# One load of 40 KB rows issued as five loads of 8 KB rows, in a two-layer autoencoder

## What was changed

The load on ScalarE's queue is issued as five loads of 8 tiles each. Each of them has 128 rows of 8 KB, where the one load had 128 rows of 40 KB. All five count up the same semaphore, and TensorE waits for the sum of all of them, as before for the one. The constant of the wait becomes larger for the second half.

```diff
+LAST_LOADS = 5
...
                 for c in range(CHUNKS):
-                    pe.wait_ge(x_loaded[c], half * 16 + 16)
+                    pe.wait_ge(x_loaded[c], half * (16 * (LAST_LOADS if c == CHUNKS - 1 else 1)) + 16)
...
                     act.wait_ge(x_used, (half + 1) * CHUNKS)
-                    act.dma_start(x_sb[:, CUTS[-2] * HB:CUTS[-1] * HB],
-                                  x[half + 1, :, CUTS[-2] * HB:CUTS[-1] * HB]).then_inc(x_loaded[CHUNKS - 1], 16)
+                    wide = (CUTS[-1] - CUTS[-2]) * HB // LAST_LOADS
+                    for begin in range(CUTS[-2] * HB, CUTS[-1] * HB, wide):
+                        act.dma_start(x_sb[:, begin:begin + wide],
+                                      x[half + 1, :, begin:begin + wide]).then_inc(x_loaded[CHUNKS - 1], 16)
                 act.wait_ge(total_ready, half + 1)
```

## What the kernel has to compute

```python
VOCAB, DIM, BATCH = 10202, 32, 512
h = jax.nn.sigmoid(x @ w + b)        # (512, 10202) @ (10202, 32)
y_pred = jax.nn.sigmoid(h @ w.T)     # (512, 32) @ (32, 10202)
return y_pred
```

## The kernel as it stood

| | |
|---|---|
| time, median of 3 runs (lowest to highest) | 107.68 us (107.64 to 107.82) |
| the profiled execution's own time | 107.91 us |
| its span in the trace | 106.1 us |
| TensorE, busy | 61.9 us (58%) |
| ScalarE, busy | 39.3 us (37%) |
| DMA queue of SyncE (q1) | 1296 packets, 37.93 MB, 83.2% of 16 engines' span |
| DMA queue of ScalarE (q10) | 144 packets, 5.24 MB, 12.1% |
| HBM read, written | 22.28 MB, 20.89 MB, 407 GB/s over the span |
| chain that ended last, its largest shares | PE 32%, DMA 28%, ACT 18% |
| the load on ScalarE's queue, issue to landing | 20.3 us |

### Its profile

How to read it: one execution, slowest core, us unless ns; L and a number is a source line. 1 busy time by engine, 2 the same in 40 slices (tenths; PEclk the granted TensorE clock), 3 DMA queues, 4 the chain that set the end, 5 groups by cost and what they waited for, 6 DMA issues and landing times.

```text
span 106.1 us, 1163 instructions
## 1 busy us (share of the span) xinstructions
PE 61.9 (58%) x504; PEld 27.6 (26%) x504; DVE 3.9 (4%) x5; ACT 39.3 (37%) x44; POOL 2.1 (2%) x11
## 2 busy tenths in 40 slices
PE   0069001993009977999999999699999900000000
PEld 0069000451004523333333554333333300000000
DVE  0007400000000010000000000100000000000000
ACT  4000000000000005999999500199999990000000
POOL 5200000000000000000000000000000000000000
PEclk9999999999955699999999999999999995555555
DMA  2999969996999599959969998999989999998960
GB/s 66 425 498 494 479 262 494 494 479 262 485 494 494 247 494 494 494 247 494 485 262 461 492 400 369 446 492 415 400 364 441 449 439 442 495 415 385 431 292 15
DMA packets 1442, 43.21 MB, mean 407 GB/s; under 512 B 160, under 2 KB 160, under 8 KB 160
## 3 DMA queue, kind: packets, MB, share of 16 engines
q1 hardware_dynamic: 1296, 37.93, 83.2%
q10 hardware_dynamic: 144, 5.24, 12.1%
HBM read 22.28 MB, written 20.89 MB: 407 GB/s over the span
## 4 chain that ended last, share of the span: by engine, by line
PE 32%; DMA 28%; ACT 18%; ACTq 1%; DVE 1%; SPq 1%; issue 1%
DMA x_sb<-x 28%; ACT x_sb L188 17%; PE logits_ps L154 16%; PE logits_ps L137 15%; PE logits_ps L144 1%; ACT y_sb L188 1%; ACT h_sb L183 1%; ACTq L34 1%; DVE partial_sb L169 1%; SPq L90 0%; SPq L83 0%
## 5 line engine op out<-in xcount | busy, mean ns | idle before, releaser
L154 PE MATMUL logits_ps<-wT_sb,h_sb 32*128 32x512 f32 x160 | 33.9, 634 | 1.5 <-ACT h_sb L183 1.1
L137 PE MATMUL logits_ps<-x_sb,wb_sb 128*32 128x256 f32 x320 | 22.2, 444 | 14.4 <-DMA x_sb<-x 14.4
L188 ACT ACTIVATE y_sb<-logits_ps 128x1024 f32<-128x1024 f32 x20 | 18.4, 1133 | 1.2 <-PE logits_ps L154 1.2
L188 ACT ACTIVATE x_sb<-logits_ps 128x1024 f32<-128x1024 f32 x20 | 18.4, 1133 | 1.2 <-PE logits_ps L154 1.2
L137 PEld LDWEIGHTS logits_ps<-x_sb,wb_sb 128*32 128x32 f32 x320 | 11.3, 128 | 25.4 <-DMA x_sb<-x 15.3
L154 PEld LDWEIGHTS logits_ps<-wT_sb,h_sb 32*128 32x128 f32 x160 | 11.5, 183 | 23.0 <-ACT y_sb L188 10.3
L183 ACT ACTIVATE h_sb<-logits_ps,wb_sb 128x256 f32<-128x256 f32 x2 | 0.9, 474 | 43.7 <-PE logits_ps L144 43.7
L125 PE MATMUL logits_ps<-ident,wb_sb 128*128 128x128 f32 x20 | 4.5, 422 | 6.2 <-DMA wb_sb<-wb 6.2
L125 PEld LDWEIGHTS logits_ps<-ident,wb_sb 128*128 128x128 f32 x20 | 4.1, 228 | 6.2 <-issue 6.2
L164 DVE COPY wT_sb<-logits_ps 128x1024 f32<-128x1024 f32 (+1 forms) x3 | 3.0, 1042 | 8.7 <-PE logits_ps L125 8.7
L169 DVE COPY partial_sb<-logits_ps 128x256 f32<-128x256 f32 x2 | 0.8, 424 | 54.1 <-PE logits_ps L137 54.1
(11 more groups left out here) (1 smaller groups left out, 0.1 us busy)
## 6 DMA issues: line engine op xcount, KB each, us to landing
x_sb<-x SPq DMA_DIRECT2D x3, 5120.0 KB, 20.4
y<-y_sb SPq DMA_DIRECT2D x2, 5101.0 KB, 20.2
x_sb<-x ACTq DMA_DIRECT2D x1, 5120.0 KB, 20.3
y<-x_sb SPq DMA_DIRECT2D x1, 5101.0 KB, 18.1
y<-x_sb SPq DMA_DIRECT2D x1, 3053.0 KB, 15.2
y<-x_sb SPq DMA_DIRECT2D x1, 2048.0 KB, 13.5
wb_sb<-wb SPq DMA_DIRECT2D x1, 1280.5 KB, 5.4
```

Of the source, the lines that this page charges most:

```text
L137: step = nc.tensor.matmul(partial_ps[g * D:(g + 1) * D, :], wb_sb[:, t * D:(t + 1) * D], x_sb[:, t * HB:(t + 1) * HB], start=t < GROUPS, s ...
L154: step = nc.tensor.matmul(logits_ps[:, n % PAIR_BUFFERS, i, :], h_sb[rows, b * P:(b + 1) * P], wT_sb[rows, j * BANK:(j + 1) * BANK], start ...
L188: nc.scalar.activation(y_home[half][:, b, m * PAIR * BANK:(m + 1) * PAIR * BANK], logits_ps[:, n % PAIR_BUFFERS, :, :], ACT.Sigmoid).then_ ...
```

## Expected

The prediction took the sixteen DMA engines, moving 43 MB in 106.1 us, to bound the kernel. It added 0.3 to 0.85 us of delay to 107.68 us and predicted 108.25 us, range 107.6 to 109.1.

## Timing with the edit

Run time went up by 2.6%.

The change makes the kernel slower: 110.46 us (median of 6, 110.10 to 111.15) against 107.75 us (median of 6, 107.46 to 108.49); the ratio is 1.0255, interval 1.0222 to 1.0287. The span of the profiled execution went from 106.1 to 108.5 us, its own time from 107.91 to 110.67 us.

What follows compares the result with a forecast made beforehand.

Steps and rivals of the forecast that it cites:

- Four more issues at about 0.41 us each add 1.64 us: ScalarE, before the hidden sigmoid: each extra load issue costs 0.36 us and a small gap, against 0.79 us of slack.
- Most engines already idle before the first store: DMA engines, 53 to 54 us: only 41 GB/s, so most idle a fraction of a microsecond; a later store widens this.
- a delay of 0.85 us: Hidden sigmoid starts some 0.85 us later, and with it first-half decode, first store and all of the second half.
- One late engine hides 0.5 us of the delay: End of the span, last slice at 15 GB/s: if the same late engine sets the end, it hides perhaps 0.5 us.
- The split load lasts about as long: Second half's load on ScalarE's queue: about the old duration despite short rows; needed only at about 62 us.

## Afterwards

### Why the prediction was wrong

The kernel is slower because ScalarE stands in its five load issues for 5.64 us, with the sigmoid of the hidden units next in its order. That sigmoid starts at 45.10 us instead of 39.78, the first store is issued at 57.04 us instead of 50.78, when the loads are already done, and the DMA engines, whose last store ends the kernel, stand idle for about two microseconds. Two runs show it from both sides: the same five loads issued by SyncE took 107.62 us (ratio to before 0.9984, 0.9951 to 1.0016), and the old single load with ScalarE kept busy for 5.8 us took 110.25 us (1.0221, 1.0169 to 1.0273), against 110.46 us (1.0255, 1.0222 to 1.0287) for the change.

Point by point:

- **Four more issues at about 0.41 us each add 1.64 us: the step that failed.** They added 5.64 - 0.38 = 5.26 us, with 2.72 us for the second issue and 1.32 us for the third. I had taken the price from the single issue of before, which had no other issue right ahead of it on its queue. The Trainium skill's page "DMA: Bandwidth & Descriptors", in "Issuing engines are not separate DMA queues", calls the time that an issue takes usually small relative to the DMA. Here one issue took 2.72 us, where the five loads took 9.6 us (median) from issue to landing, and the measurement decides.
- **What makes an issue stand.** Not the short rows: four loads of 32 partitions with rows of 40 KB stood too, for 1.90 and 2.01 us in the second and third issue. Hardly the packets: one issue on ScalarE with the same 640 packets of 8 KB took 0.41 us in the one execution of it that was traced, though half of its executions, not traced, took 109.91 us and more. Not the engine: with the load ahead of them issued by ScalarE too, its five issues took 2.64 us. Not the five loads: SyncE issued them in 2.30 us. What these two quick series of issues share is that a load of their own queue was already being served. In the change, ScalarE's queue was new and the engines were still on SyncE's load; the first row of its first load started at 41.82 us, and the second issue ended at 42.53 us. The exact rule is open: with the four loads of 32 partitions, the second issue ended at 40.69 us, 1.2 us before the first row of its queue started. And no run tells the newness of a queue from the rows that the engines still have of the other one.
- **Most engines already idle before the first store: wrong, a misread window.** The profile counts a row's bytes where the row starts, and a window of 1 us is shorter than a 40 KB row (1.51 us or more), so 41 GB/s from 53 to 54 us only meant that one row started in it. Fifteen rows of the load, started from 52.35 to 52.74 us, were still moving until 54.20 us and later, and the sixteenth engine was on an instruction load until 53.58 us. The store, issued at 50.78 us, had its first row started at 54.20 us, while in the change 57.89 - 57.04 = 0.85 us were enough: the store had some 2.57 us of slack, where I had put a gap. By that slack a delay of 0.85 us, as forecast, would not have moved the time; with the five loads issued by SyncE the first store went out 0.39 us later than before, without loss.
- **One late engine hides 0.5 us of the delay: right in kind, larger in size.** Before, one engine ended its last load row at 57.10 us, when fourteen had gone over to the store by 54.9 us. With the change the first store is issued 6.26 us later; 2.57 us of this is slack, so its first row starts 3.69 us later, and the half microsecond in which the engines stand before the last store comes on top. So the first part of the last store lands 4.36 us later, at 107.20 instead of 102.84 us, but its last part lands only 2.40 us later, at 108.14 instead of 105.74 us. The late engine hid about 2 us, not 0.5.
- **The split load lasts about as long: right.** Its last part landed at 56.97 us, not later than before (58.96), and TensorE did not wait for it.
- **Not foreseen: TensorE's clock.** TensorE idles while ScalarE stands, from 40.53 to 45.62 us, and the granted clock is 0.50, the 1.2 GHz level, when the decode starts; before it was 1.00. The first output step comes 2.65 us behind the sigmoid instead of 1.71.

The sum as measured: ScalarE's stall 4.54 us (4.57 us from the joined sum at 40.53 to the sigmoid at 45.10, against 0.03 us before), the slow clock 0.94 us, and 0.78 us because the first half's sum itself came later in that execution (39.35 for 38.57 us, of which 0.56 us are slower matmuls, 7.30 us for 6.74). Together 6.26 us, as seen at the store. So the step that failed, the price of the issues, is by far the largest part of the delay; the slack and the late engine, both undervalued, kept the loss at 2.7 us.

### What to carry to other kernels

Before splitting a load, look at which engine issues it and what stands behind the issue in that engine's order: the second of several issues in a row, on a queue that the DMA engines had not begun to serve, took 2.72 us here, and a compute engine stood with it. Give several loads in a row to an engine that has nothing to do, as SyncE here. And read idle DMA engines from windows that are several rows long, or from the starts and ends of the packets themselves, since a row counts where it starts.

### What the runs showed of the hardware that was not expected

- A newly used queue was served 3.1 to 3.7 us after its first issue, while the engines stayed on the rows of the other one. ScalarE's load, issued at 38.63 us, had its first row started at 41.77 us, when SyncE's load was nearly through. With the load ahead of it issued by ScalarE too, at 24.36 us in the middle of a long load of SyncE, the first row started at 28.06 us, after which the two alternated in stretches of about 1.5 us, the length of one 40 KB row. That loads from different issuing engines share the same 16 DMA engines and interleave is also what the Trainium skill says in "DMA: Bandwidth & Descriptors", section "Issuing engines are not separate DMA queues", and the trace agrees.
- Four loads of 32 partitions with 40 KB rows moved 224 GB/s, where 128 partitions moved 448 GB/s in the same run; a 40 KB row took 3.18 us instead of 1.51 us. By the Trainium skill's page "SBUF — State Buffer", section "Door 1: The DMA port swizzle", DMA bandwidth depends on how many of the 16 ports the partitions reach, and partitions 0 to 31 reach 8 of them. The trace agrees with the half.
- Rows of 8 KB took 0.309 us each and rows of 40 KB 1.514 us, so per byte short rows cost 2% more: 5 x 0.309 = 1.545 us.
